# Expert tiles shared by two experts: 22 tiles of routed rows instead of 25

## The chip, the cores and the metric

The kernel runs on one core of a Trainium2 chip (trn2). The metric is the device time of one execution in microseconds (us). TensorE is called PE in the profile, its weight loads PEld, VectorE DVE, ScalarE ACT, GpSimd POOL, and SyncE, which issues most transfers, SP. A measurement here is the median of a few executions.

## The reference

The program is one layer of a small vision tower: 32 images of 36 patches, that is 1152 tokens of width 256. After a patch embedding, a sigmoid attention and a layer norm comes the part that matters here, a mixture of 8 experts with hidden width 352, of which each token uses two:

```python
scores = jax.nn.softmax(xf @ gate_w.T, axis=-1)
_, idx = lax.top_k(scores + gate_b, 2)
w = jnp.take_along_axis(scores, idx, axis=-1)          # weights of the two experts
h = silu((x @ w1[e] + b1[e]) * (x @ w3[e] + b3[e]))    # per token, for both its experts e
y = sum over the two of w * (h @ w2[e] + b2[e])
z = the same expert form with shared weights sw1, sw3, sw2
out = layernorm(x + y + z)
```

All tensors are float32. The routed work is 1152 x 2 = 2304 rows, each to be multiplied with its own expert's weights.

## The kernel before, in words

**Routing.** For each token VectorE finds its two experts and, with counts that TensorE forms by a product with a triangular matrix, the place of each of the 2304 rows in a list sorted by expert (`find_slots`). Each expert's part of the list is rounded up to whole tiles of 128 rows, so the list has at most (2304 - 8) // 128 + 8 = 25 tiles (`R`), and each tile belongs to one expert, whose number is in `eid` (`find_experts`). The list of tokens by place is made by 18 small matrix products (`slot_tokens`), from which `find_tokens` makes the rows to gather.

**Tiles.** All 25 tiles are always computed. GpSimd gathers the 128 rows of a tile from DRAM by an indirect transfer (`gather`, two buffers), and TensorE works through `step(r)`: `up(r)` multiplies the tile with w3 (float32) and with w1, `x_transpose(r + 1)` and `hid_transpose(r - 1)` turn the next tile's rows and the previous tile's hidden values, and `down(r - 2)` multiplies with w2. The w1 product is made of three products of a rounded type (fp32r): x_hi with w1_lo, x_hi with w1_hi, x_lo with w1_hi, where hi and lo are the rounded part and the rest. A float32 product is two instructions in the trace, one of fp32r is one. Weights of all experts lie in SBUF and are addressed by the expert's number, which each engine reads from `eid` into a register (`value_load`). w1 itself is no longer in SBUF as float32 at this time, only its two parts.

**The others.** VectorE's `gate(r)` adds the biases b1 and b3 to the two products (line 932, `up1` and `up3`), makes the rest x_lo of the next tile (line 923), and multiplies (line 942). ScalarE takes the transposed values out of PSUM and applies the silu (line 711). VectorE's `keep_y` takes the result out, and GpSimd scatters it to DRAM (`y_rows`). Every order is written by hand and held by semaphores; TensorE, VectorE and ScalarE run tiles 4 to 23 as a loop of two tiles, and tile 24 behind it. At the end SP fetches the scattered rows of each token, and the sums and the last layer norm follow.

**Around the routing.** While VectorE routes, TensorE computes the shared expert (`shared_up`, `shared_down`), whose gates (line 960) and sums (line 966) stand in VectorE's queue between the parts of the routing: `shared_gate(4)` behind `find_slots`, `keep_shared(1)` behind `find_experts` and `find_rows`.

## Time and profile before

| | us |
|---|---|
| median of 3 runs (lowest, highest) | 222.99 (222.53, 223.34) |
| the profiled execution, its own time | 223.68 |
| its span in the trace | 221.9 |
| TensorE busy | 207.5 (93%) |
| VectorE busy | 126.2 (57%) |
| ScalarE busy | 106.4 (48%) |
| GpSimd busy | 92.2 (42%) |

The profiled execution took 1.78 us more than its span, for what lies outside of the trace, and 0.69 us more than the median. A share of busy time is a mean over stages: embedding to about 27 us, attention to 63, routing beside the shared expert to 98, the 25 tiles to 200, and the final sums. The chain of waits follows the end of the program back to what released each piece, so that what it names is what set the time.

### The profile page before, as it was taken

The numbers are of one execution on the slowest core, as the hardware profiler recorded it, in microseconds if no ns is written. First come the engines' busy times: TensorE is split into PE (matmuls) and PEld (weight loads), VectorE is DVE, ScalarE is ACT, GpSimd is POOL, SyncE is SP. The second block draws the span as 40 slices with busy tenths as digits, with TensorE's granted clock in tenths as the row PEclk, the third lists the DMA queues.
The fourth block names the chain that finished last, engine by engine and source line by source line (L and its number), as shares of the span: only waits on it lengthen the run. The fifth ranks groups of instructions, "written<-read, shape, count | busy, mean of one in ns | idle before, by whom it ended". The sixth has DMA issues, their size and how long they took to land.

```text
span 221.9 us, 5675 instructions
## 1 busy us (share of the span) xinstructions
PE 207.5 (93%) x1834; PEld 166.3 (75%) x1835; DVE 126.2 (57%) x366; ACT 106.4 (48%) x241; POOL 92.2 (42%) x132
## 2 busy tenths in 40 slices
PE   8889989998999999999999999999999999999770
PEld 7889866776766557776888888888888888887550
DVE  2789445454448879745464654645646556341672
ACT  5857697665562533144673443444435444321041
POOL 7700297666671000322355444554554533331061
PEclk9999999999999999999999999999999999999995
DMA  6999736565448860100122222122122221012934
GB/s 185 357 372 369 245 85 183 140 173 154 133 135 278 277 242 0 47 27 24 47 74 72 71 58 81 50 71 71 49 69 71 61 81 47 24 70 75 324 124 146
DMA packets 20103, 28.63 MB, mean 129 GB/s; under 512 B 2002, under 2 KB 16563, under 8 KB 20083
## 3 DMA queue, kind: packets, MB, share of 16 engines
q1 hardware_dynamic: 17684, 21.82, 30.4%
q0 software_dynamic: 2400, 6.56, 9.6%
q8 instruction: 12, 0.20, 0.4%
q14 instruction: 7, 0.06, 0.1%
HBM read 22.74 MB, written 5.64 MB: 128 GB/s over the span
## 4 chain that ended last, share of the span: by engine, by line
PE 68%; issue 9%; POOL 9%; DVE 7%; DMA 3%; ACT 1%; SPq 0%; DVEq 0%; POOLq 0%
PE ps_hi L1271 15%; PE ps_lo L1239 13%; PE ps_lo L1297 6%; PE ps_lo L1249 4%; PE ps_hi L1316 4%; PE ps_lo L1243 4%; PE ps_lo L1245 4%; PE ps_hi L1258 4%; POOL w_lo L517 3%; PE ps_hi L1189 3%; PE ps_lo L1164 2%; PE ps_hi L1227 2%; DMA yg<-y_rows 2%; PE ps_hi L1174 2%; PE ps_hi L1215 2%
## 5 line engine op out<-in xcount | busy, mean ns | idle before, releaser
L537 POOL DMA_INDIRECT xg<-h_rows,idx x25 | 24.4, 975 | 57.8 <-PE ps_hi L1227 36.7
L932 DVE TENSOR_TENSOR work<-ps_lo,scratch 128x352 f32<-128x352 f32 x50 | 23.9, 520 | 42.2 <-PE ps_lo L1249 42.2
L1271 PE MATMUL ps_hi<-w2s,hidT 128*128 x150 | 36.4, 380 | 0.0
L545 POOL DMA_INDIRECT y_rows<-yb,dest x25 | 24.7, 986 | 25.6 <-DVE yb L949 25.6
L1239 PE MATMUL ps_lo<-w3s,xT 128*128 x100 | 33.8, 459 | 0.4 <-ACT xT L703 0.4
L1271 PEld LDWEIGHTS ps_hi<-w2s,hidT 128*128 128x128 f32 x150 | 26.8, 191 | 2.7
L703 ACT ACTIVATE xT<-ps_hi 128x256 f32<-128x256 f32 x25 | 9.6, 382 | 36.1 <-PE ps_hi L1227 36.1
L1297 PE MATMUL ps_lo<-h1T,sw 128*128 128x384 f32 (+1 forms) x72 | 25.5, 493 | 0.3 <-DVE work L960 0.3
L598 ACT ACTIVATE scratch<-ps_lo 36x576 f32<-36x576 f32 x32 | 20.6, 645 | 10.5 <-PE ps_lo L1164 10.0
L1239 PEld LDWEIGHTS ps_lo<-w3s,xT 128*128 128x128 f32 x100 | 18.7, 189 | 7.2 <-issue 0.6
L1243 PE MATMUL ps_lo<-w_lo,x_hi 128*128 x50 | 22.8, 457 | 0.0
L711 ACT ACTIVATE work<-work 128x352 f32<-128x352 f32 x25 | 12.4, 496 | 16.1 <-DVE work L942 16.1
L1297 PEld LDWEIGHTS ps_lo<-h1T,sw 128*128 128x128 f32 (+1 forms) x72 | 12.4, 181 | 8.4 <-issue 3.0
L1245 PE MATMUL ps_lo<-w_hi,x_hi 128*128 x50 | 16.0, 321 | 0.0
L517 POOL TENSOR_TENSOR w_lo<-w1s,w_hi 128x352 fp32r<-128x352 f32 x16 | 14.5, 939 | 0.1
L827 DVE TENSOR_TENSOR scratch<-ps_hi,small_t 128x128 f32<-128x128 f32 x32 | 7.7, 282 | 10.2 <-PE ps_hi L1174 10.2
L667 ACT ACTIVATE work<-ps_lo,small_t 128x384 f32<-128x384 f32 (+1 forms) x9 | 5.2, 578 | 17.2 <-PE ps_lo L1297 17.2
L942 DVE TENSOR_TENSOR work<-work 128x352 f32<-128x352 f32 x25 | 13.0, 519 | 0.2
L949 DVE COPY yb<-ps_hi 128x256 f32<-128x256 f32 x25 | 10.5, 422 | 3.4 <-PE ps_hi L1271 3.4
L1258 PE MATMUL ps_hi<-ident,work 128*128 128x128 f32 (+1 forms) x75 | 12.3, 273 | 0.0
L1189 PE MATMUL ps_hi<-scratch 128*32 128x72 f32 x512 | 11.4, 229 | 0.8 <-ACT scratch L598 0.6
L1249 PE MATMUL ps_lo<-w_hi,x_lo 128*128 x50 | 12.2, 325 | 0.0
(187 smaller groups left out, 413.6 us busy)
## 6 DMA issues: line engine op xcount, KB each, us to landing
w1s<-in_w SPq DMA_DIRECT2D x8, 352.0 KB, 9.1
w3s<-in_w SPq DMA_DIRECT2D x8, 352.0 KB
scratch<-in_b SPq DMA_DIRECT2D x2, 1408.0 KB, 9.0
yg<-y_rows SPq DMA_DIRECT2D x9, 256.0 KB, 5.3
w2s<-in_w SPq DMA_DIRECT2D x8, 256.0 KB
wp<-in_wp_T SPq DMA_DIRECT2D x2, 864.0 KB, 8.1
wp<-in_wp_T SPq DMA_DIRECT2D x6, 272.0 KB, 4.6
h_rows<-resid SPq DMA_DIRECT2D x9, 128.0 KB, 2.1
```

The costliest lines, as they stand in the source:

```text
L517: nc.gpsimd.tensor_tensor(w1_lo[:, at], w1s[:, at], w1_hi[:, at], ALU.subtract).then_inc(w1_lo_ready, 1)
L537: nc.gpsimd.indirect_dma_start(out=xg[:, r % 2, :], out_offset=None, in_=h1_dram, in_offset=bass.IndirectOffsetOnAxis(ap=idx[:, r:r + 1], ...
L545: nc.gpsimd.indirect_dma_start(out=y_dram, out_offset=bass.IndirectOffsetOnAxis(ap=dest[:, r:r + 1], axis=0), in_=yb[:, r % 2, :], in_offs ...
L598: nc.scalar.activation(att[u][keys, :, queries].rearrange("k (p x) q -> k p x q", p=PAIRS), ps_lo[keys, PAIRS * u:PAIRS * (u + 1), 0:C * H ...
L932: v.tensor_tensor(dst, ps_lo[:, u * 2 + i, 0:HID], b13[:, bass.ds(e * H2 + i * HID, HID)], ALU.add).then_inc(done, 1)
L1239: mm(ps_lo[:, u * 2 + 1, 0:HID], xT[:, u, c * P:(c + 1) * P], w3s[:, c, bass.ds(e * HID, HID)], start=(c == 0), stop=(c == C - 1))
L1243: mm(ps_lo[:, u * 2, 0:HID], x_hi[:, u, c * P:(c + 1) * P], w1_lo[:, bass.ds(e * C * HID + c * HID, HID)], start=(c == 0), stop=False)
L1245: mm(ps_lo[:, u * 2, 0:HID], x_hi[:, u, c * P:(c + 1) * P], w1_hi[:, bass.ds(e * C * HID + c * HID, HID)], start=False, stop=False)
L1249: last = mm(ps_lo[:, u * 2, 0:HID], x_lo[:, u, c * P:(c + 1) * P], w1_hi[:, bass.ds(e * C * HID + c * HID, HID)], start=False, stop=(c == ...
L1258: last = nc.tensor.transpose(ps_hi[0:m, 1, j * P:(j + 1) * P], hid[:, u, s:s + m], ident[:, :])
L1271: last = mm(routed_y_bank(r), hidT[0:m, u, j, :], w2s[0:m, j, bass.ds(e * D, D)], start=(j == 0), stop=(j == NHC - 1))
L1297: last = mm(ps_lo[0:rows, 2 * u + j, 0:GT], sw13[:, c, at:at + rows], h1T[:, c, g * GT:(g + 1) * GT], start=(c == 0), stop=(c == C - 1))
```

## The change

Each expert's rows are now rounded up to halves of 64 rows. Rows that fill whole tiles of 128 go to at most 18 pure tiles; an expert's last half, if it has an odd number of them, goes into one half of one of four mixed tiles, so that a mixed tile holds rows of two experts. At most (2304 - 8) // 64 + 8 = 43 halves give 22 tiles (`R`). The mixed tiles stand at positions 5, 9, 13 and 17 (`MIX_POS`); in `eid` partitions 0 to 63 hold the expert of a tile's first half and partitions 64 to 127 that of its second.

- TensorE multiplies a mixed tile in two column halves: output rows 0 to 63 with one expert's weights and rows 64 to 127 with the other's, both over all 128 rows of the array. w1 is used there as one float32 product, from `mix_w1`, in place of the three fp32r ones.
- SP brings the weights that are needed for that (w1 of both experts and w3 of the second from DRAM, w2 of the second from its place in SBUF) into `mix_w1`, `mix_w3` and `mix_w2`, in space of `resid` and `h1T` that is no longer used, 1.06 MB from DRAM and 0.35 MB from SBUF for each mixed tile. The loads for a mixed tile wait until the one before it has been multiplied.
- VectorE reads a second expert number in a mixed tile, behind the wait for the product, adds the second expert's biases to all rows, waits for that, and adds the first expert's to rows 0 to 63. The biases of all experts lie in SBUF (`b13`), as before.
- VectorE's `find_slots` and `find_experts` have the arithmetic of the halves.
- The loops of TensorE and VectorE are over four tiles, four times, for tiles 4 to 19; ScalarE's stays a loop of two. Tiles 20 and 21 stand behind the loops.

```diff
-    R = (TOP * TOK - E) // P + E
+    HALF = P // 2
+    R = -(-((TOP * TOK - E) // HALF + E) // 2)
+    MIXES = E // 2
+    PURE = R - MIXES
+    LOOP0, BODY, MIX_AT = 4, 4, 1
+    LOOP1 = LOOP0 + BODY * MIXES
+    MIX_POS = [LOOP0 + BODY * i + MIX_AT for i in range(MIXES)]
...
+            sp.wait_ge(eid_ready, 1)
+            sp.wait_ge(weights_loaded, 16 * (3 * E + 1))
+            for i, n in enumerate(MIX_POS):
+                own = sp.value_load(eid[0:1, n:n + 1], min_val=0, max_val=E - 1)
+                e = sp.value_load(eid[HALF:HALF + 1, n:n + 1], min_val=0, max_val=E - 1)
+                if i:
+                    sp.wait_ge(mm1_done, MIX_POS[i - 1] + 1)
+                else:
+                    sp.wait_ge(h1_stored, 16 * NT)
+                    sp.wait_ge(y_ready, SF)
+                    sp.wait_ge(sup_done, UNITS - 1)
+                for at, w, x in ((mix_w1[:, 0], w1, own), (mix_w1[:, 1], w1, e), (mix_w3, w3, e)):
+                    sp.dma_start(at, w[bass.ds(x, 1)].rearrange("o (c p) n -> p (o c) n", p=P)).then_inc(mix_up_loaded, 16)
+                if i:
+                    sp.wait_ge(mm2_done, SF + MIX_POS[i - 1] + 1)
+                sp.dma_start(mix_w2[:, 0:NHC - 1, :], w2s[:, 0:NHC - 1, bass.ds(e * D, D)]).then_inc(mix_down_loaded, 16)
+                sp.dma_start(mix_w2[0:TAIL + 1, NHC - 1, :],
+                             w2s[0:TAIL + 1, NHC - 1, bass.ds(e * D, D)]).then_inc(mix_down_loaded, 16)
...
-            def gate(r, u):
+            def gate(r, u, mixed=False):
                 e = dve.value_load(eid[0:1, bass.ds(r, 1)], min_val=0, max_val=E - 1)
                 dve.wait_ge(mm1_done, r + 1)
                 if not isinstance(r, int) or r >= 1:
                     dve.wait_ge(gated_ready, r)
+                if mixed:
+                    other = dve.value_load(eid[HALF:HALF + 1, bass.ds(r, 1)], min_val=0, max_val=E - 1)
+                    for i, dst in enumerate((up1, up3)):
+                        v.tensor_tensor(dst, ps_lo[:, u * 2 + i, 0:HID], b13[:, bass.ds(other * H2 + i * HID, HID)],
+                                        ALU.add).then_inc(other_ready, 1)
+                    dve.wait_ge(other_ready, 2 * (r // BODY) if isinstance(r, int) else (r - MIX_AT) // 2)
                 for i, (dst, done) in enumerate(((up1, up1_ready), (up3, up3_ready))):
-                    v.tensor_tensor(dst, ps_lo[:, u * 2 + i, 0:HID], b13[:, bass.ds(e * H2 + i * HID, HID)],
-                                    ALU.add).then_inc(done, 1)
+                    rows = slice(0, HALF if mixed else P)
+                    v.tensor_tensor(dst[rows, :], ps_lo[rows, u * 2 + i, 0:HID],
+                                    b13[rows, bass.ds(e * H2 + i * HID, HID)], ALU.add).then_inc(done, 1)
...
+                def halves(bank, c, own, other):
+                    for at, w in ((0, own), (HALF, other)):
+                        last = mm(ps_lo[at:at + HALF, bank, 0:HID], xT[:, u, c * P + at:c * P + at + HALF], w,
+                                  start=(c == 0), stop=(c == C - 1))
+                    return last
+
+                if mixed is not None:
+                    pe.wait_ge(mix_up_loaded, mixed * 12)
+                    for c in range(C):
+                        halves(u * 2 + 1, c, w3s[:, c, bass.ds(e * HID, HID)], mix_w3[:, c, :])
+                    for c in range(C):
+                        last = halves(u * 2, c, mix_w1[:, 0, c, :], mix_w1[:, 1, c, :])
+                    last.then_inc(mm1_done, 1)
+                    return
...
+                if mixed is not None:
+                    pe.wait_ge(mix_down_loaded, mixed * 8)
                 for j, m in enumerate(ROWS):
-                    last = mm(routed_y_bank(r), hidT[0:m, u, j, :], w2s[0:m, j, bass.ds(e * D, D)],
-                              start=(j == 0), stop=(j == NHC - 1))
+                    own, start, stop = w2s[0:m, j, bass.ds(e * D, D)], j == 0, j == NHC - 1
+                    if mixed is None:
+                        last = mm(routed_y_bank(r), hidT[0:m, u, j, :], own, start=start, stop=stop)
+                    else:
+                        mm(routed_y_bank(r)[0:HALF, :], hidT[0:m, u, j, 0:HALF], own, start=start, stop=stop)
+                        last = mm(routed_y_bank(r)[HALF:P, :], hidT[0:m, u, j, HALF:P], mix_w2[0:m, j, :],
+                                  start=start, stop=stop)
...
-            with pe.Fori(LOOP0, LOOP1 - 1, 2) as r:
-                step(r, 0)
-                step(r + 1, 1)
+            with pe.Fori(LOOP0, LOOP1 - BODY + 1, BODY) as r:
+                for k in range(BODY):
+                    step(r + k, k % 2, r if k == MIX_AT else None, r if k == MIX_AT + 2 else None)
```

TensorE, `up` of one tile in the loop before (a row is line, operation, output <- inputs, output shape; rows that only compute addresses are left out; `w_lo` and `w_hi` are the two parts of w1):

```order
L1239 MATMUL ps_lo<-w3s,xT 128x352
L1239 MATMUL ps_lo<-w3s,xT 128x352
L1243 MATMUL ps_lo<-w_lo,x_hi 128x352
L1245 MATMUL ps_lo<-w_hi,x_hi 128x352
L1243 MATMUL ps_lo<-w_lo,x_hi 128x352
L1245 MATMUL ps_lo<-w_hi,x_hi 128x352
L1249 MATMUL ps_lo<-w_hi,x_lo 128x352 x2
```

TensorE, `up` of a mixed tile now (`h1T` and `resid` hold the loaded weights):

```order
L1305 MATMUL ps_lo<-w3s,xT 64x352
L1305 MATMUL ps_lo<-h1T,xT 64x352
L1305 MATMUL ps_lo<-w3s,xT 64x352
L1305 MATMUL ps_lo<-h1T,xT 64x352
L1305 MATMUL ps_lo<-resid,xT 64x352 x4
```

Four float32 products of half the output rows each for w3 and four for w1 stand where two float32 and six fp32r products stood.

VectorE, `gate` of one tile in the loop before:

```order
L927 ISA
L927 TENSOR_LOAD eid
L927 ISA x2
L932 TENSOR_TENSOR work<-ps_lo,scratch 128x352
L932 TENSOR_TENSOR work<-ps_lo,scratch 128x352
L923 TENSOR_TENSOR x_lo<-xT,x_hi 128x256
L942 TENSOR_TENSOR work<-work 128x352
```

VectorE, `gate` of a mixed tile now, from behind the wait for the product (the first read of `eid` is ahead of it, as before):

```order
L978 ISA
L978 TENSOR_LOAD eid
L978 ISA x2
L980 TENSOR_TENSOR work<-ps_lo,scratch 128x352
L980 TENSOR_TENSOR work<-ps_lo,scratch 128x352
L985 TENSOR_TENSOR work<-ps_lo,scratch 64x352
L985 TENSOR_TENSOR work<-ps_lo,scratch 64x352
L969 TENSOR_TENSOR x_lo<-xT,x_hi 128x256
L995 TENSOR_TENSOR work<-work 128x352
```

A second read of `eid` and two adds over all rows have come ahead of the two adds, which have 64 rows now.

VectorE, the head of `find_slots` before:

```order
L976 TENSOR_SCALAR count_i<-ps_hi 128x8
L977 TENSOR_SCALAR room<-count_i 128x8
L978 TENSOR_TENSOR cmp_c<-room,tri_i 128x64
L980 TENSOR_REDUCE sstart<-cmp_c 128x8
L981 TENSOR_TENSOR place<-ps_hi,sstart 128x72
```

VectorE, the same place now:

```order
L1029 TENSOR_SCALAR count_i<-ps_hi 128x8
L1030 TENSOR_SCALAR room<-count_i 128x8
L1031 TENSOR_SCALAR room<-count_i 128x8
L1032 TENSOR_TENSOR scratch<-room,tri_i 128x128
L1034 TENSOR_REDUCE sstart<-scratch 128x16
L1036 TENSOR_TENSOR tend<-sstart,room 128x16
L1037 TENSOR_SCALAR mixed_at<-tend 128x1
L1038 SCALAR_TENSOR_TENSOR jump<-sstart,mixed_at,tend 128x8
L1040 TENSOR_TENSOR scratch<-ps_hi,room 128x72
L1042 TENSOR_TENSOR place<-ps_hi,sstart 128x72
L1044 TENSOR_TENSOR scratch<-scratch,jump 128x72
L1046 TENSOR_TENSOR place<-place,scratch 128x72
```

Five small operations have become twelve, and two of the old ones are twice as wide.

## Rows read from the trace of the kernel before

**Rows 1.** The page: span, and TensorE's busy us (share) x instructions.

```profile
span 221.9 us, 5675 instructions
...
PE 207.5 (93%) x1834; PEld 166.3 (75%) x1835; DVE 126.2 (57%) x366; ACT 106.4 (48%) x241; POOL 92.2 (42%) x132
```

**Rows 2.** Two stretches: length; busy PE, PEld, DVE, ACT, POOL; clock, DMA share, GB/s.

```profile
79.00:98.40 19.40, 19.01 (x93) 13.38 (x92) 15.05 (x60) 5.39 (x11) 3.15 (x3) 1.00 0.16 56
112.14:192.00 79.86, 79.86 (x421) 67.75 (x421) 43.93 (x101) 36.28 (x106) 37.32 (x39) 1.00 0.21 64
```

**Rows 3.** Chain of waits, one tile: start us, us, what.

```profile
148.09 1.18 PE ps_lo L1239 x4
...
150.23 0.22 PE ps_hi L1227 x2
150.45 0.33 PE ps_hi L1258 x3
150.77 1.30 PE ps_hi L1271 x6
```

**Rows 4.** Timeline, same tile: start us, us, engine, line; [idle before <-releaser].

```profile
146.38 0.96 DVE L932 TENSOR_TENSOR work<-ps_lo,scratch 128x352 f32<-128x352 f32 x2 [1.83 <-PE ps_lo L1249]
...
147.36 0.43 DVE L923 TENSOR_TENSOR x_lo<-xT,x_hi 128x256 fp32r<-128x256 f32 x1
...
147.70 0.52 DVE L942 TENSOR_TENSOR work<-work 128x352 f32<-128x352 f32 x1
...
148.33 0.50 ACT L711 ACTIVATE work<-work 128x352 f32<-128x352 f32 x1 [0.57 <-DVE work L942]
...
150.18 0.34 PEld L1258 LDWEIGHTS ps_hi<-ident,work 128*128 128x128 f32 x3
```

**Rows 5.** Chain of waits in the attention stage, small matmuls side by side.

```profile
59.00 0.49 PE ps_lo L1164 x16
...
60.08 0.64 PE ps_hi L1189 x32
```

**Rows 6.** Weight loads of line 1189: duration ns min/median/max.

```profile
L1189 PEld LDWEIGHTS ps_hi<-scratch x512: 105/110/111, 28.7 to 65.1; 128*32 128x32 f32 x171
```

**Rows 7.** All instructions of line 927, VectorE's queue: duration ns min/median/max.

```profile
L927 DVEq FUSED_REGOPS  x35: 46/190/206, 100.1 to 192.6; - x35
L927 DVEq TENSOR_LOAD <-eid x25: 300/306/550, 99.5 to 192.2; - x25
```

**Rows 8.** Timeline, VectorE in the routing stage.

```profile
76.39 0.29 DVE L905 TENSOR_TENSOR scratch<-scratch,tri_i 128x128 f32<-128x128 f32 x1
...
79.80 0.17 DVE L976 TENSOR_SCALAR count_i<-ps_hi 128x8 int32<-128x8 f32 x1 [0.28 <-PE ps_hi L1332]
...
80.72 0.23 DVE L981 TENSOR_TENSOR place<-ps_hi,sstart 128x72 f32<-128x72 f32 x1
80.99 0.31 DVE L983 TENSOR_TENSOR tmp<-hot,place 128x144 f32<-128x144 f32 x1
...
82.25 0.62 DVE L990 TENSOR_TENSOR scratch<-iota_row,slot_hi 128x450 bf16<-128x450 int32 x1
...
89.85 0.37 DVE L999 TENSOR_TENSOR scratch<-tile_at,tend 128x200 f32<-128x200 f32 x1
```

**Rows 9.** Timeline, routing stage: where TensorE follows VectorE closely.

```profile
83.70 0.61 DVE L960 SCALAR_TENSOR_TENSOR work<-ps_lo,small_t,work 128x384 f32<-128x384 f32 x1
...
84.66 2.34 PEld L1297 LDWEIGHTS ps_lo<-h1T,sw 128*128 128x128 f32 x8
...
92.34 0.75 DVE L966 TENSOR_TENSOR acc<-ps_hi,resid 128x256 f32<-128x256 f32 x2
93.04 2.68 PEld L1316 LDWEIGHTS ps_hi<-w2s,hsT 128*128 128x128 f32 x12
```

**Rows 10.** DMA issues: KB each, median us from issue to landing.

```profile
scratch<-in_b SPq DMA_DIRECT2D x2, 1408.0 KB, 9.0
...
xg<-h_rows,idx POOLq DMA_INDIRECT x25, 3.0
```

More of the change, by code:

```diff
@@ L50, in vit_layer @@
     DT = 3
-    R = (TOP * TOK - E) // P + E
+    HALF = P // 2
[5 more added lines that the diff above has]
+    MIX_POS = [LOOP0 + BODY * i + MIX_AT for i in range(MIXES)]
+    PURE_POS = [n for n in range(R) if n not in MIX_POS]
+    SLOT = [PURE + MIX_POS.index(n) if n in MIX_POS else PURE_POS.index(n) for n in range(R)]
     MIXED = (0, 1, 4)
@@ L793, in _ @@
             v.tensor_scalar(own_head[:, :], iota_f[:, 0:HPP], head_f[:, :], None, ALU.is_equal)
[L794 removed]
+            link(v.tensor_scalar(half_at[:, :], part[:, :], -HALF, None, ALU.bitwise_and))
+            link(v.tensor_copy(half_at_f[:, :], half_at[:, :]))
+            bodies = tile_at[:, LOOP0:LOOP1].rearrange("p (i k) -> p i k", k=BODY)
+            pure = iota_f[:, LOOP0:LOOP0 + (BODY - 1) * MIXES].rearrange("p (i k) -> p i k", k=BODY - 1)
+            for at, slots in ((tile_at[:, 0:LOOP0], iota_f[:, 0:LOOP0]),
+                              (bodies[:, :, 0:MIX_AT], pure[:, :, 0:MIX_AT]),
+                              (bodies[:, :, MIX_AT], iota_f[:, PURE:R]),
+                              (bodies[:, :, MIX_AT + 1:BODY], pure[:, :, MIX_AT:BODY - 1]),
+                              (tile_at[:, LOOP1:R], iota_f[:, LOOP1 - MIXES:PURE])):
+                v.tensor_scalar(at, slots, float(P), half_at_f[:, :], ALU.mult, ALU.add)
             for k in range(TOP):
@@ L966, in keep_shared, with step @@
                 v.tensor_tensor(acc[:, t, :], y_bank(t), resid[:, t, :], ALU.add).then_inc(y_ready, 1)
-            def step(r, u):
-                gate(r, u)
+            def step(r, u, mixed=False):
+                gate(r, u, mixed)
                 if not isinstance(r, int) or r >= 2:
@@ new lines, in find_slots @@
+                link(v.scalar_tensor_tensor(out=jump[:, :], in0=sstart[:, 1, :], scalar=mixed_at[:, :],
+                                            in1=tend[:, 0, :], op0=ALU.add, op1=ALU.subtract))
+                v.tensor_tensor(over[:, :, :], before_own, room[:, 0, :].unsqueeze(1).broadcast_to([P, NT, E]),
+                                ALU.is_ge)
+                link(v.tensor_tensor(place[:, :, :], before_own,
+                                     sstart[:, 0, :].unsqueeze(1).broadcast_to([P, NT, E]), ALU.add))
@@ L983, in find_slots @@
+                link(v.tensor_tensor(over[:, :, :], over[:, :, :],
+                                     jump[:, :].unsqueeze(1).broadcast_to([P, NT, E]), ALU.mult))
+                link(v.tensor_tensor(place[:, :, :], place[:, :, :], over[:, :, :], ALU.add))
                 link(v.tensor_tensor(tmp[:, :, :, :], hot[:, :, :, :],
@@ L1259, in hid_transpose, with down @@
                 last.then_inc(htr_done, 1)
-            def down(r, u):
+            def down(r, u, mixed=None):
                 e = pe.value_load(eid[0:1, bass.ds(r, 1)], min_val=0, max_val=E - 1)
@@ L1425, in _ @@
                 step(r, r % 2)
-            with pe.Fori(LOOP0, LOOP1 - 1, 2) as r:
-                step(r, 0)
-                step(r + 1, 1)
+            with pe.Fori(LOOP0, LOOP1 - BODY + 1, BODY) as r:
+                for k in range(BODY):
+                    step(r + k, k % 2, r if k == MIX_AT else None, r if k == MIX_AT + 2 else None)
             for r in range(LOOP1, R):
```

73 lines of the change are left out of this document (43 added, 30 removed).

## The prediction

> **What bounds the kernel now.** I read the page first. The span is 221.9 us and TensorE is busy for 207.5 of it, 93% [rows 1]. That share is a mean, so the stages come next: from 112.14 to 192.00 TensorE is busy for all of 79.86 us, VectorE for 43.93 and GpSimd for 37.32, at a granted clock of 1.00 [rows 2]. In this stretch stand tiles 4 to 23, which makes 79.86 / 20 = 3.99 us per tile. The chain of waits, read third, says the same from the other end: within a tile it never leaves TensorE [rows 3]. The two w3 products, four instructions, take 1.18 us, the six w1 products last from 149.27 to 150.23, 0.96 us, then the two transposes 0.22, three more 0.33 and the w2 product 1.30. The sum is 3.99. So in the tiles a microsecond less of TensorE's work is a microsecond less of time, until something else is late. In the routing stage the matter is less simple: TensorE is busy for 19.01 of 19.40 us, but VectorE for 15.05 [rows 2], and TensorE follows it closely at some places, which the timeline must show.
>
> **Three tiles less.** 25 tiles become 22, all of them computed in either kernel, and a pure tile has the same instructions as before: 3 x 3.99 = 12.0 us less. The three gathers and scatters that go with them were hidden. What runs behind the last tile stays as it was.
>
> **A mixed tile on TensorE.** Before, `up` takes 1.18 + 0.96 = 2.14 us and `down` 1.30. Four w3 instructions of 352 columns in 1.18 us are 0.295 us each. The mixed `up` has 8 products of two instructions, 16 x 0.295 = 4.72 us one after another, and `down` 12 instructions of 1.30 / 6 = 0.217, 2.60 us. If the column halves run fully side by side, it is half of that, 2.36 and 1.30, and a mixed tile costs only 2.36 - 2.14 = 0.22 us more than a pure one. If they run one after another, it costs 2.58 + 1.30 = 3.88 more.
>
> The trace has no product on halves of 128 x 64, but it has two near kinds in the attention stage. The scores (line 1164) stand on four quarters of 64 x 64: 16 instructions of 144 columns, each 0.295 x 144 / 352 = 0.121 us long, 1.93 us in a row, take 0.49 [rows 5], which is 3.9 at once, 98% of four. The attention products (line 1189) stand on four strips of 32 output rows over all 128 rows of the array: 32 instructions of 72 columns, 32 x 0.060 = 1.93 us, take 0.64 us [rows 5], 3.0 at once, 75% of four. Both have the order that the mixed tile has, two instructions for one place and then two for the next, so this order does not by itself keep the places from running together. I take 90% of two, nearer to the 64-wide rows, and keep 75% and 100% as bounds: `up` 2.36 / 0.9 = 2.62 (+0.48), `down` 1.44 (+0.14), 0.62 more per mixed tile, and 4 x 0.62 = 2.5 us. The bounds are 4 x 0.22 = 0.9 us and, with 3.15 and 1.73, 4 x 1.44 = 5.8 us.
>
> The Trainium skill (TensorE: Matmul & The Clock Gate, Part 3: Packing small matmuls — row/col tiling) gives a speed-up of 2.38 for three column tiles, 79% of three; by that share, as an estimate, a mixed tile would cost about 1.2 us more than a pure one and the forecast would be about 2.3 us higher. The trace stands on both sides of it, with 75% and 98%.
>
> **A mixed tile on VectorE.** What hides VectorE's work is TensorE's next tile. Before, the two bias adds start at 146.38, the product of the two at 147.70, the silu runs from 148.33 to 148.83, and TensorE's `hid_transpose` asks for it at 150.18 [rows 4]: 1.35 us to spare. In a mixed tile two more adds come ahead, 0.98 us (146.38 to 147.36, where the next operation begins [rows 4]; I take 64 partitions to cost as much as 128), and the second read of `eid`. That read stands behind the wait for the product, so nothing hides it, while the first one stands ahead of it. It takes 0.306 and its address arithmetic 0.19 us [rows 7]; 0.50 with hardly any bound below, since it can't start early. With some 0.1 us for the wait on the first two adds and for the address behind it, the chain is 1.6 us longer, against 1.35: TensorE waits 0.25 us in the tile behind each mixed one, 4 x 0.25 = 1.0 us. Behind the `gate` in VectorE's queue stand the next tile's x_lo and `keep_y`. x_lo runs from 147.36 to 147.79 before [rows 4] and is needed for the last two of the six w1 products, 0.32 us ahead of 150.23 [rows 3]: it would be ready at about 149.4, needed at 149.9. `keep_y` begins behind the product, at 148.2 (147.70 + 0.52), would come at about 149.8, and is needed done by the next `down`, at 150.77 [rows 3]. Both are just in time. Bounds: nothing (no stall, if the arithmetic overlaps), and 0.5 us per tile with a read of 0.550 [rows 7], 2.0 us. ScalarE and GpSimd have no more work per tile than before.
>
> **Routing.** From `count_i` at 79.80 to `tmp` at 80.99 VectorE needs 1.19 us for five operations [rows 8]. Now there are twelve, each waiting for the one before it but for two. Small ones come every 0.20 us, those of 72 columns every 0.27 (80.72 to 80.99), those of 128 columns take 0.29 (line 905) and 0.32 with the wait [rows 8]: six small ones (1.2), two of 128 (0.64) and four of 72 (1.05), 2.9 us, 1.7 more. The three operations of 450 columns behind them, the first of them 0.62 [rows 8], have 396 now and give back about 0.2. `find_slots` so ends 1.5 us later. Behind it in the queue stands `shared_gate(4)`, done at 84.31, and TensorE loads weights for what needs it at 84.66 [rows 9], so 0.35 us are to spare and TensorE is 1.15 us late. `find_experts` compares 352 instead of 200 columns and sums them: 200 cost 0.37 and 450 cost 0.62 [rows 8], so 0.15 us more in each, 0.3. Then `keep_shared(1)`, which starts at 92.34 and ends at about 92.75 before, is 1.8 us late, and TensorE asks for it at 93.04 [rows 9]: 0.3 us to spare, so TensorE is 1.5 us late in all. From there on VectorE waits for TensorE and catches up. The routing costs 1.5 us, with bounds of 0.9 (if only half of the added waits show) and 2.2. The five small operations that build `tile_at` in the embedding, in place of one, cost nothing as far as VectorE waits there for ScalarE; without that cover it would be up to 1.0 us (six more operations, of 0.17 to 0.20 each at most), which I leave to the bounds.
>
> **The weights of mixed tiles.** 1.06 MB from DRAM and 0.35 MB within SBUF are issued by SP, which has nothing else to do between 80 and 200 us, so that no queue is moved. The nearest row is the pair of bias loads, 2.8 MB landing 9.0 us after issue [rows 10]; in proportion 1.06 MB would take 3.4 us, and at most 9.0. Between the product of one mixed tile and the start of the next lie three tiles and the rest of one, 3 x 3.99 + 1.85 = 13.8 us. The first set has five tiles. I cost it at nothing. The gathers share the 16 DMA engines with it, at a share of 0.21 now [rows 2]; a gather lands 3.0 us after its issue [rows 10] and its tile is wanted about 7 us after issue, so it can bear a delay of 3.4.
>
> **The sum.** -12.0 + 2.5 + 1.0 + 1.5 = -7.0 us. The profiled execution, 223.68 us (span 221.9 and 1.78 around it), would become 216.7; it was 0.69 above the median of 222.99, from which I forecast 216.0. With the lower bounds it is -12.0 + 0.9 + 0 + 0.9 = -10.2, 212.8; with the upper ones -12.0 + 5.8 + 2.0 + 2.2 = -2.0, 221.0.
>
> **Rivals.**
>
> *Halves one after another.* The 3.88 us of above in four tiles are 15.5, and -12.0 + 15.5 + 1.0 + 1.5 = +6.0, 229.0 us, slower than before. It decides from (12.0 - 2.5) / 4 = 2.4 us per mixed tile on. For it speaks that no row has halves of 64 over the full depth; against it that four strips of full depth run three at once [rows 5].
>
> *Weight loads that lie bare.* A mixed tile has 28 half-wide loads, and if TensorE could not load one half while the other runs, each would stand in the way: at the 0.110 us of a 32-wide load [rows 6] 3.1 us per tile, with the 0.22 above 13.2 in all, and +3.7, 226.7 us. Against it: 32 such loads and their products take 0.64 us together [rows 5], while 32 x 0.110 is 3.5. The Trainium skill (the same page and section) has the rule that a weight load overlaps with matmuls in flight only where the row group differs, and both halves have the same one; by that rule this is what comes, and rows 5 and 6 speak against it.
>
> *Transfers in the way.* If the mixed tile's loads hold up the gathers or scatters around them by 1 to 2 us beyond their cover, four times, or one load misses its tile, 3 to 6 us of the gain are gone: 219 to 222, about 220.5. For it speaks that a load begins when the gather of the next tile but one does; against it the sums above.
>
> *The change doesn't save tiles.* 43 halves need 22 tiles whatever the routing, and TensorE's row order has them, so I give this nothing.
>
> **Chances.** The forecast with its bounds 0.72, transfers 0.12, halves one after another 0.09, bare loads 0.04, and 0.03 for something that leaves the time about as it was. A measurement tells 0.3%, 0.7 us, from no change. Transfers could end on either side of that, mostly on the faster: faster 0.83, same 0.03, slower 0.14. The forecast's own range is 212.8 to 221.0; with the near end of the transfers it is 212.8 to 221.2, and what is left out is mostly the two slow cases.
>
> **What would show it.** 18 tiles of 3.99 us remain in the chain. A mixed `up` of 2.4 to 2.9 us and a mixed `down` of 1.3 to 1.6 show the halves side by side; 4.7 and 2.6 show them in a row. Weight loads of the mixed lines with idle time of the matmuls before them would show bare loads. The wait of `hid_transpose` for the silu, 0.25 us behind each mixed tile, and none elsewhere. `keep_shared(1)` starting at about 94.1 us instead of 92.34, and the first tile 1.5 us later than before. No wait of TensorE for a transfer between the first tile and the last. The forecast is wrong if the halves share less than 60% or if VectorE's chain in a mixed tile is over 2 us longer.

## The result and the profile after

The changed kernel takes 220.34 us (median of 4 runs, 219.82 to 220.75); the kernel before, on the same chip, 223.17 (4 runs, 222.53 to 223.57). The ratio is 0.987, with a 95% interval from 0.984 to 0.990: 2.8 us faster, where 7.0 were forecast. The two profiled executions differ by 3.4 (223.68 and 220.25), as the one before lay 0.5 above its median. The page of the changed kernel, its head and its TensorE row, to be laid beside [rows 1]:

```profile
span 218.5 us, 5545 instructions
...
PE 201.1 (92%) x1819; PEld 151.0 (69%) x1820; DVE 125.1 (57%) x372; ACT 101.6 (46%) x226; POOL 87.9 (40%) x126
```

TensorE is busy for 6.4 us less, but the span is only 3.4 us shorter: 3 us more of it are idle. To see where, cut each trace at the first w3 product of the first tile and at that of the last one. Two stretches, of before and then of after (length; busy PE, PEld, DVE, ACT, POOL; clock, DMA share, GB/s):

```profile
98.32:191.84 93.52, 93.13 (x489) 78.53 (x488) 51.73 (x118) 43.91 (x129) 42.02 (x43) 1.00 0.20 62
```

```profile
99.63:188.72 89.09, 86.50 (x474) 63.75 (x473) 48.51 (x111) 38.79 (x114) 37.48 (x37) 1.00 0.38 121
```

The stretch has become 4.43 us shorter, and begins 1.31 us later. TensorE idled 0.39 us in it before and idles 2.59 now, at the same granted clock. That understates the waits, since the row of a product reaches past the start of the next one. The tiles tell more. TensorE's time by tiles, from one tile's first w3 product to the next one's:

| | before | after |
|---|---|---|
| tiles 0, 1, 2, 3 | 2.16, 3.41, 4.09, 3.99 | 2.16, 3.75, 4.09, 3.99 |
| each tile from 4 on | 3.99 | |
| tile 4, ahead of the first mixed tile | | 4.10 |
| mixed tile 5 (9, 13, 17: 4.42 to 4.43) | | 4.42 |
| tile 6 behind it (10, 14, 18: 4.94 to 4.95) | | 4.91 |
| tile 7, with `down` of the mixed one (11, 15, 19: 4.22 to 4.23) | | 4.23 |
| tile 8 (12, 16: 4.18 to 4.20) | | 4.18 |
| tile 20, the last but one | 3.99 | 4.10 |

So the 17 tiles from 4 to 20 take 75.10 us where 17 x 3.99 = 67.8 would be without mixed tiles: 7.3 us, of which 4 x 0.94 = 3.8 stand in the tile behind each mixed one, and 3.5 in the others. Three tiles fewer give 12.0, tile 1 takes 0.34, the routing 1.31, and what runs behind the last tile gives back 0.3: -12.0 + 7.3 + 0.3 + 1.3 - 0.3 = -3.4, the difference of the spans.

The timeline of the changed kernel shows the tile behind the mixed one. First the end of the mixed product and what VectorE makes of it (start, us, engine, line; in brackets the idle time before and what ended it):

```profile
118.95 1.35 PE L1305 MATMUL ps_lo<-resid,xT 128*64 128x352 f32 x8
...
120.23 0.44 PE L1292 MATMUL ps_hi<-ident,xg 128*128 128x128 f32 x2
...
121.41 0.96 DVE L980 TENSOR_TENSOR work<-ps_lo,scratch 128x352 f32<-128x352 f32 x2 [3.06 <-issue]
...
122.51 0.95 DVE L985 TENSOR_TENSOR work<-ps_lo,scratch 64x352 f32<-64x352 f32 x2
...
123.71 0.51 DVE L995 TENSOR_TENSOR work<-work 128x352 f32<-128x352 f32 x1
...
124.26 0.50 ACT L748 ACTIVATE work<-work 128x352 f32<-128x352 f32 x1 [2.28 <-DVE work L995]
...
124.80 0.30 PEld L1337 LDWEIGHTS ps_hi<-ident,work 128*128 128x128 f32 x3 [0.38 <-ACT work L748]
...
125.65 1.16 PEld L1354 LDWEIGHTS ps_hi<-w2s,hidT 128*128 128x128 f32 x6 [0.55 <-issue]
```

The mixed product ends at about 120.3, yet the first add starts at 121.41 and VectorE's idle time before it is ended by "issue", that is by nothing another engine did: it is the second read of `eid` with its arithmetic, 1.1 us. Then TensorE waits twice. 0.38 us go to the silu, which is late. The 0.55 behind it are again "issue": `down` begins with a read of `eid` of TensorE's own, which stands behind the wait for the silu. In a pure tile the silu is early, and that read is done while the products of the tile still run (in tile 3 it takes 0.30 us at 110.8, and the products last until 111.77); here TensorE has nothing left to run. The reads themselves, in the sequencers' queues of VectorE and TensorE (ns min/median/max, first and last start):

```profile
L978 DVEq FUSED_REGOPS  x8: 64/127/190, 120.4 to 174.3; - x8
L978 DVEq TENSOR_LOAD <-eid x4: 526/530/532, 120.5 to 173.8; - x4
```

```profile
L1341 PEldq TENSOR_LOAD <-eid x22: 296/302/317, 107.0 to 193.5; - x22
```

The second number of a mixed tile, in partition 64, takes 0.53 us to read, where 0.306 is the median of the reads before [rows 7].

The table of waits over the tiles (waiter, releaser: us in total, times, longest) gives the sums:

```profile
DVE work L980 <- issue: 12.2, 4, 3.1
PEld ps_lo L1305 <- issue: 5.0, 28, 0.3
...
PEld ps_hi L1354 <- issue: 2.3, 4, 0.6
PEld ps_hi L1292 <- issue: 2.2, 4, 0.5
PEld ps_hi L1337 <- ACT work L748: 1.7, 5, 0.4
...
PE ps_lo L1318 <- ACT xT L740: 0.7, 1, 0.7
```

PEld's 5.0 us at L1305, inside the mixed products, are idle time of the weight loads alone: the products run on above them.

The halves within a mixed tile run side by side. Four rows of its w3 product, two pairs:

```profile
118.06 0.46 PE L1305 MATMUL ps_lo<-w3s,xT 128*64 x1
...
118.07 0.46 PE L1305 MATMUL ps_lo<-h1T,xT 128*64 128x352 f32 x1
...
118.36 0.46 PE L1305 MATMUL ps_lo<-w3s,xT 128*64 x1
...
118.36 0.46 PE L1305 MATMUL ps_lo<-h1T,xT 128*64 128x352 f32 x1
```

A pair starts every 0.295 us, the pace of one full-width instruction.

### The profile page after: what moved, and what is told of

Same layout as the page of the kernel before. It is cut to its first block and busy times, and to the rows that moved or that the text cites. A ratio compares the mean times of both kernels' runs of the same rounds, so it can differ in the third digit from the quotient of the medians.

```text
span 218.5 us, 5545 instructions
## 1 busy us (share of the span) xinstructions
PE 201.1 (92%) x1819; PEld 151.0 (69%) x1820; DVE 125.1 (57%) x372; ACT 101.6 (46%) x226; POOL 87.9 (40%) x126
## 5 line engine op out<-in xcount | busy, mean ns | idle before, releaser
L985 DVE TENSOR_TENSOR work<-ps_lo,scratch 128x352 f32<-128x352 f32 (+1 forms) x44 | 21.0, 519 | 25.5 <-PE ps_lo L1328 23.7
L582 POOL DMA_INDIRECT y_rows<-yb,dest x22 | 21.7, 986 | 30.9 <-DVE yb L1002 21.2
L1354 PE MATMUL ps_hi<-w2s,hidT 128*128 (+1 forms) x108 | 26.6, 383 | 1.3 <-issue 1.3
L1318 PE MATMUL ps_lo<-w3s,xT 128*128 x72 | 24.8, 466 | 0.7 <-ACT xT L740 0.7
L1354 PEld LDWEIGHTS ps_hi<-w2s,hidT 128*128 128x128 f32 (+1 forms) x108 | 19.3, 190 | 4.2 <-issue 2.3
L1318 PEld LDWEIGHTS ps_lo<-w3s,xT 128*128 128x128 f32 x72 | 13.1, 188 | 7.0 <-issue 2.5
L1322 PE MATMUL ps_lo<-w_lo,x_hi 128*128 x36 | 16.4, 456 | 0.0
L1324 PE MATMUL ps_lo<-w_hi,x_hi 128*128 x36 | 11.5, 321 | 0.0
L995 DVE TENSOR_TENSOR work<-work 128x352 f32<-128x352 f32 x22 | 11.4, 518 | 0.2
L1254 PEld LDWEIGHTS ps_hi<-scratch 128*32 128x32 f32 x512 | 8.6, 109 | 3.8 <-issue 3.8
```

Source lines behind the costliest of these rows:

```text
L582: nc.gpsimd.indirect_dma_start(out=y_dram, out_offset=bass.IndirectOffsetOnAxis(ap=dest[:, SLOT[r]:SLOT[r] + 1], axis=0), in_=yb[:, r % 2, ...
L985: v.tensor_tensor(dst[rows, :], ps_lo[rows, u * 2 + i, 0:HID], b13[rows, bass.ds(e * H2 + i * HID, HID)], ALU.add).then_inc(done, 1)
L1254: last = mm(ps_hi[32 * g:32 * g + 32, 0, c * TT:(c + 1) * TT], vt[u][:, h * 32:(h + 1) * 32], att[u][:, (p * C + c) * HPP + a, :], start=( ...
L1318: mm(ps_lo[:, u * 2 + 1, 0:HID], xT[:, u, c * P:(c + 1) * P], w3s[:, c, bass.ds(e * HID, HID)], start=(c == 0), stop=(c == C - 1))
L1322: mm(ps_lo[:, u * 2, 0:HID], x_hi[:, u, c * P:(c + 1) * P], w1_lo[:, bass.ds(e * C * HID + c * HID, HID)], start=(c == 0), stop=False)
L1324: mm(ps_lo[:, u * 2, 0:HID], x_hi[:, u, c * P:(c + 1) * P], w1_hi[:, bass.ds(e * C * HID + c * HID, HID)], start=False, stop=False)
```

## The experiments

Each kernel is the changed one with the edit shown, and is compared with the kernel before by runs taken together with it (medians 222.67, 222.97 and 222.89 us in three such groups). "The tile behind" is tile 6.

### a_hoist: VectorE's second read ahead of the wait

```diff
                 e = dve.value_load(eid[0:1, bass.ds(r, 1)], min_val=0, max_val=E - 1)
+                if mixed:
+                    other = dve.value_load(eid[HALF:HALF + 1, bass.ds(r, 1)], min_val=0, max_val=E - 1)
                 dve.wait_ge(mm1_done, r + 1)
...
-                    other = dve.value_load(eid[HALF:HALF + 1, bass.ds(r, 1)], min_val=0, max_val=E - 1)
```

> The changed kernel, with VectorE's second read of eid in a mixed tile moved ahead of its wait for the product. Theory 1 (VectorE's chain sets the tile behind each mixed one: it took 4.91 to 4.95 us instead of 3.99, since the read and its arithmetic cost about 1.0 us behind the wait and the silu comes 0.3 to 0.4 us too late): the read is hidden, the tile behind a mixed one goes back to 3.99 to 4.1 us, and the time falls by about 3.6 us, to 216.7. Rival (TensorE's switching from halves to full width costs the time, or the transfers): the tile behind stays near 4.9 and the time within 1 us of 220.3.

Measured: 216.13 us, ratio 0.968 (0.963 to 0.972). The tile behind goes from 4.91 to 4.00 us, and no other tile changes by more than 0.1. The same places of its timeline, the product's end here at about 120.2:

```profile
120.39 0.95 DVE L981 TENSOR_TENSOR work<-ps_lo,scratch 128x352 f32<-128x352 f32 x2 [2.12 <-PE ps_lo L1306]
...
121.49 0.95 DVE L986 TENSOR_TENSOR work<-ps_lo,scratch 64x352 f32<-64x352 f32 x2
...
123.24 0.50 ACT L748 ACTIVATE work<-work 128x352 f32<-128x352 f32 x1 [1.34 <-DVE work L996]
...
124.32 0.34 PEld L1338 LDWEIGHTS ps_hi<-ident,work 128*128 128x128 f32 x3
```

The idle time before the first add is now ended by TensorE's product, the silu is done at 123.74, and TensorE's load at 124.32 has no wait before it. The read takes as long as ever (0.53 us), now beside TensorE's work. Two more adds alone, without the read, cost nothing: the silu is done 0.58 us before TensorE asks.

### b_down and h_both: TensorE's read for `down` ahead of the transposes

```diff
-            def down(r, u, mixed=None):
-                e = pe.value_load(eid[0:1, bass.ds(r, 1)], min_val=0, max_val=E - 1)
+            def down(r, u, mixed=None, e=None):
...
+                e = None
+                if not isinstance(r, int) or r >= 2:
+                    e = pe.value_load(eid[0:1, bass.ds(r - 2, 1)], min_val=0, max_val=E - 1)
```

The second hunk stands in `step`, ahead of the transposes. b_down has this edit alone, h_both has it and that of a_hoist.

> The changed kernel with TensorE's read of the expert's number for down moved ahead of the transposes; VectorE's late read stays. Theory 2: of the 0.93 us that the tile behind a mixed one is longer, 0.3 to 0.4 is TensorE's wait for the silu and 0.5 the read for down, which can only start when that wait is over; so these four tiles go from 4.93 to about 4.4 us and the time falls by about 2 us, to 218.3. Rival: the whole 0.93 is the wait for the silu, and nothing changes.

> As the run before, and TensorE reads the expert's number for down ahead of the transposes instead of behind them. Theory 1: the read is exposed only where TensorE has waited for the silu, so with the wait gone this adds nothing: 216.7, within 0.5 us of the run before. Rival: TensorE's register reads cost something in each tile, also the pure ones; then it is faster by another 1 us or more.

Measured: b_down 217.80 us, ratio 0.977 (0.974 to 0.980), the tile behind 4.37; h_both 216.47, ratio 0.972 (0.966 to 0.978), the tile behind 4.00 as in a_hoist. So the 0.92 us of the tile behind are 0.54 of TensorE's exposed read and 0.38 of the late silu, the two waits of the timeline; and with the silu as early as in a_hoist, the place of TensorE's read doesn't matter. One cause, the late chain, makes both.

### j_ownfirst: the first expert's adds ahead of the second read

```diff
+                rows = slice(0, HALF if mixed else P)
+                for i, (dst, done) in enumerate(((up1, up1_ready), (up3, up3_ready))):
+                    v.tensor_tensor(dst[rows, :], ...)            # first expert, rows 0 to 63
                 if mixed:
                     other = dve.value_load(...)
-                        v.tensor_tensor(dst, ...)
+                        v.tensor_tensor(dst[HALF:P, :], ...)      # second expert, rows 64 to 127
```

> The changed kernel with VectorE's adds of a mixed tile on disjoint rows: first the first expert's biases on rows 0 to 63, then the read of eid, then the second expert's on rows 64 to 127. The four adds and the late read stay. If the read runs beside the adds, the silu is in time and the tile behind a mixed one is 4.0 to 4.2 us, about 3 us less in all, 217.3. If the read waits for the adds, it costs as much as before and the time stays within 1 us of 220.3.

Measured: 217.82 us, ratio 0.978 (0.975 to 0.980), the tile behind 4.34. Between the two pairs of adds VectorE idles only 0.27 us:

```profile
121.03 0.95 DVE L979 TENSOR_TENSOR work<-ps_lo,scratch 64x352 f32<-64x352 f32 x2 [2.11 <-PE ps_lo L1305]
122.24 0.97 DVE L984 TENSOR_TENSOR work<-ps_lo,scratch 64x352 f32<-64x352 f32 x2 [0.27 <-issue]
...
124.23 0.50 ACT L748 ACTIVATE work<-work 128x352 f32<-128x352 f32 x1 [1.70 <-DVE work L995]
...
124.96 0.34 PEld L1337 LDWEIGHTS ps_hi<-ident,work 128*128 128x128 f32 x3
...
125.63 1.16 PEld L1354 LDWEIGHTS ps_hi<-w2s,hidT 128*128 128x128 f32 x6 [0.33 <-issue]
```

The sequencer reads on while the adds run, so most of the 1.1 us is hidden behind 0.95 us of work. It is what stands ahead of a read that decides its price.

The expected 4.0 to 4.2 us were missed, and the last three rows show by what. The silu is done at 124.73 and the transposes don't wait for it, but w2's loads still start late: TensorE's read for `down` can begin only when the silu is done. From the silu's end to the start of w2's product it takes 0.89 to 0.91 us here, in the changed kernel (124.76 to 125.65) and in c_full. So a silu that is in time for the transposes can be too late for `down`. In a_hoist 123.74 + 0.89 = 124.63 is just ahead of w2's product at 124.75.

### c_full: mixed tiles at full width

```diff
-                        halves(u * 2 + 1, c, w3s[:, c, bass.ds(e * HID, HID)], mix_w3[:, c, :])
-                        last = halves(u * 2, c, mix_w1[:, 0, c, :], mix_w1[:, 1, c, :])
+                            last = mm(ps_lo[:, bank, 0:HID], xT[:, u, c * P:(c + 1) * P], w[c],
+                                      start=(c == 0), stop=(c == C - 1))
...
-                    if mixed is None:
+                    if True:
```

> The changed kernel with the products of a mixed tile at full width with the first expert's weights alone, float32 for w1, so that the second expert's weights are left out of the products; transfers, waits and VectorE's work stay. Theory 1: halves ran side by side at 0.295 us per pair, as fast as full width, and what they cost over full width is only the change of tile shape at their ends, 0.2 to 0.6 us per mixed tile, so the time falls by 1 to 2.5 us, to 218 to 219.3; the tile behind a mixed one stays at about 4.9. Rival (halves are free): the same time within 0.5 us.

Measured, with the second expert's weights left out: 217.89 us, ratio 0.977 (0.973 to 0.982). Its mixed tile on TensorE:

```profile
117.65 1.35 PE L1308 MATMUL ps_lo<-w3s,xT 128*128 x4
118.83 1.35 PE L1308 MATMUL ps_lo<-resid,xT 128*128 128x352 f32 x4
120.02 0.38 PE L1292 MATMUL ps_hi<-ident,xg 128*128 128x128 f32 x2
...
121.86 1.35 PE L1313 MATMUL ps_lo<-w3s,xT 128*128 x4
```

The w3 and w1 products take 1.18 and 1.19 us, and the tile 4.21: 0.22 more than a pure one, for w1 as one float32 product. Tiles 4, 7 and 8 take 4.01, 4.00 and 3.99. The tile behind takes 5.06, more than in the changed kernel: VectorE's chain is as late, and TensorE comes to wait for it sooner. So of the 0.87 us per mixed tile that the halves and w1 cost together, 0.65 is the halves' price, and it is spread over the tiles in which the width changes, from 128 columns to 64 and back, once for `up` and once for `down`: four changes, 0.16 us each on average. The rows of the changed kernel at two of them:

```profile
117.71 0.13 PEld L1305 LDWEIGHTS ps_lo<-w3s,xT 128*64 128x64 f32 x1 [0.33 <-issue]
...
120.23 0.20 PEld L1292 LDWEIGHTS ps_hi<-ident,xg 128*128 128x128 f32 x2 [0.55 <-issue]
120.23 0.44 PE L1292 MATMUL ps_hi<-ident,xg 128*128 128x128 f32 x2
```

At a change the load and its product start at the same time: the load didn't run ahead of the products before it, as those of the next transposes and of w2 do in the same trace. The Trainium skill (TensorE: Matmul & The Clock Gate, Part 3: Packing small matmuls — row/col tiling) says that a weight load overlaps with matmuls in flight only where the row group differs. All halves have the same row group, and inside a mixed tile the trace doesn't agree: if every one of 28 loads of 0.14 us stood bare, that would be 3.9 us per tile, and it is 0.65 in all. Only at the four changes of width does a load wait as by the rule; full-width loads of the same row group run ahead too (w2's first load at 120.73, its product at 120.83). Why a change of width holds the load back was not tried.

### e_serial and n_group8: the same products, half by half

e_serial multiplies one half's w3 (four instructions), then the other's, then w1 likewise, and in `down` one half's six and then the other's. n_group8 puts eight instructions of one half (w3 and w1) ahead of eight of the other, in `up` alone. In e_serial:

```diff
-                    for c in range(C):
-                        halves(u * 2 + 1, c, w3s[:, c, bass.ds(e * HID, HID)], mix_w3[:, c, :])
+                        for at, w in ((0, own), (HALF, other)):
+                            for c in range(C):
+                                last = mm(ps_lo[at:at + HALF, bank, 0:HID], xT[:, u, c * P + at:c * P + at + HALF],
+                                          w[c], start=(c == 0), stop=(c == C - 1))
```

> The changed kernel with the products of a mixed tile ordered half by half (all of rows 0 to 63 of a matrix, then all of rows 64 to 127) in place of alternating. If products start in order and only neighbours on different halves overlap, up has 13 slots of 0.295 us instead of 8 (+1.5) and down 11 of 0.217 instead of 6 (+1.1): 2.6 us more in each mixed tile, 10 in all, 230 us. If TensorE ran halves side by side whatever their order, the time would stay at 220.3.

> The changed kernel with the 16 instructions of a mixed up in two groups: eight for rows 0 to 63, then eight for rows 64 to 127. In groups of four TensorE overlapped the halves fully (4.47 us per mixed tile), in groups of six down lost 0.48 us, about two slots. That fits a look ahead of four instructions to the other half: with groups of eight, four slots of 0.295 us more, 5.6 us per mixed tile, 4.7 us in all, 225. If the depth is larger and down lost its 0.48 in another way, the mixed tile stays near 4.5 and the time near 220.5; if nothing overlapped in such groups, 6.5 us and 228.6.

Measured: e_serial 222.47 us, ratio 1.002 (0.999 to 1.005). That is 2.1 more than the changed kernel and far from the 230 expected of products in strict order. Its mixed tile has 4.47 us (+0.05) and the tile with the mixed `down` 4.71 (+0.48). Its first w3 instructions, and then the start of `down`:

```profile
117.95 0.51 PE L1316 MATMUL ps_lo<-w3s,xT 128*64 x1
...
117.96 0.51 PE L1316 MATMUL ps_lo<-h1T,xT 128*64 128x352 f32 x1
...
130.12 0.86 PE L1358 MATMUL ps_hi<-w2s,hidT 128*64 x3
...
130.60 0.43 PE L1358 MATMUL ps_hi<-h1T,hidT 128*64 128x256 f32 x1
```

The product with `h1T` is the fifth in the program and starts with the first. In `down` it is the seventh, and starts with the third. n_group8: 225.28 us, ratio 1.011 (1.004 to 1.018), the mixed tile 5.65 us:

```profile
118.05 1.40 PE L1315 MATMUL ps_lo<-w3s,xT 128*64 x4
...
119.28 0.46 PE L1315 MATMUL ps_lo<-resid,xT 128*64 128x352 f32 x1
...
119.29 0.51 PE L1315 MATMUL ps_lo<-h1T,xT 128*64 128x352 f32 x1
...
120.53 1.35 PE L1315 MATMUL ps_lo<-resid,xT 128*64 128x352 f32 x4
```

The ninth starts with the fifth. All three orders fit one rule: a product starts beside one up to four instructions ahead of it if that one stands on the other column half, and so ahead of those between. Counted with it, `up` in groups of eight has 12 steps of 0.295 us where pairs have 8, 1.18 us more (1.23 measured), and `down` in groups of six 8 steps of 0.217 where pairs have 6, 0.43 more (0.48 measured). The page of the Trainium skill named above says, in the same section, that matmuls start and end strictly in program order; their starts here don't.

### d_noload: no transfers for mixed tiles

```diff
-                for at, w, x in ((mix_w1[:, 0], w1, own), (mix_w1[:, 1], w1, e), (mix_w3, w3, e)):
-                    sp.dma_start(...)
...
-                sp.dma_start(mix_w2[:, 0:NHC - 1, :], ...)
...
-                    pe.wait_ge(mix_up_loaded, mixed * 12)
...
-                    pe.wait_ge(mix_down_loaded, mixed * 8)
```

> The changed kernel without the transfers of the mixed tiles' second weights and without the waits for them; the products read what lies there, so the second expert's rows are not computed with their weights. Theory 1: the transfers are hidden but for the slow register read of 0.72 us in the third tile, which falls behind them: 0.3 us less, about 220.0. Rival (transfers in the way): tiles in the loop get shorter and the time falls by over 1.5 us.

Measured, with the second expert's weights left out: 220.04 us, ratio 0.986 (0.981 to 0.990). Tile 1 takes 3.40 us as before and every other tile what it takes in the changed kernel. TensorE's read of `eid` for `up` in the changed kernel, then in this one:

```profile
L1297 PEldq TENSOR_LOAD <-eid x22: 297/310/723, 98.5 to 186.4; - x22
```

```profile
L1277 PEldq TENSOR_LOAD <-eid x22: 297/306/535, 98.3 to 186.0; - x22
```

The longest one, 0.72 us, starts at 104.3 in the changed kernel, and tile 2 begins late behind it: its input `xT` is done at 105.06, and its first product starts at 105.54, 0.48 us later, where it was 0.14 in the kernel before. So no transfer was waited for, but one slowed a register read that nothing hides. The 0.3 us between the two medians would be too small to tell by themselves; the tiles show where they come from. Gathers and scatters were not held up.

### m_noshift, i_best and k_w2late: towards a faster version

All three have the edit of a_hoist and a new order in the routing: on VectorE `shared_gate(4)` inside `find_slots`, `keep_shared(0)` and `keep_shared(1)` ahead of `weigh` and `find_rows`, and on TensorE `shared_down(1)` ahead of `slot_tokens`. m_noshift has no more; i_best starts the first set of transfers three tiles later; k_w2late delays only its w2 part, which goes from SBUF to SBUF:

```diff
+                else:
+                    sp.wait_ge(mm1_done, 4)
                 sp.dma_start(mix_w2[:, 0:NHC - 1, :], w2s[:, 0:NHC - 1, bass.ds(e * D, D)]).then_inc(mix_down_loaded, 16)
```

> Four edits together, as a faster version: VectorE's read ahead of its wait (3.8 us); the first transfers of weights begin only when the third tile is multiplied, so that TensorE's register read in the third tile is not slowed (0.35 us); in the routing VectorE does shared_gate(4) before the last part of find_slots, keep_shared(0) before weigh and keep_shared(1) before find_rows, and TensorE shared_down(1) before slot_tokens, so that the added operations are covered (about 1.0 us). 220.3 - 5.1 = 215.2; if the routing's cost is the length of VectorE's chain whatever its order, 216.2.

> As the fast version, but with the first mixed tile's transfers where the changed kernel has them, so that only the early read on VectorE and the routing order are left: the fast version lost 0.75 us in tile 4 to register reads of 1.5 to 2.0 us, which fell into its later transfers, and gained 0.35 us in tile 1. This one has 3.8 us in tile 1 and 4.1 in tile 4, and is 0.4 us faster, 215.1.

> As the run before it in this call, but of the first mixed tile's transfers only the w2 part, which goes from SBUF to SBUF, begins when four tiles are multiplied. If it is this part that slows the register reads (0.30 us without transfers, 0.72 to 1.4 us after it began), tile 1 falls from 3.8 to 3.4 us and the reads at 104 to 106 us take 0.3; 214.8. If the weights from DRAM slow them, tile 1 stays at 3.8.

| | us | ratio (95%) | first tile | tile 1 | tile 4 |
|---|---|---|---|---|---|
| m_noshift | 216.24 | 0.970 (0.964 to 0.976) | 98.85 | 3.88 | 4.10 |
| i_best | 215.50 | 0.966 (0.963 to 0.970) | 99.01 | 3.41 | 4.85 |
| k_w2late | 215.46 | 0.969 (0.962 to 0.975) | 98.87 | 3.41 | 4.32 |

The 0.4 us of tile 1 move to tile 4 with the transfers: in i_best 0.75 us, in k_w2late 0.22. TensorE's read for `down` in i_best and in k_w2late:

```profile
L1343 PEldq TENSOR_LOAD <-eid x22: 297/302/1534, 106.4 to 189.5; - x22
```

```profile
L1344 PEldq TENSOR_LOAD <-eid x22: 296/302/1205, 106.2 to 188.9; - x22
```

The 1.21 us are those of a read at 113.5. In k_w2late the loads from DRAM are issued by 101.4 and no read near them is slow; SP issues the two w2 copies like this:

```profile
110.97 0.77 SPq L468 DMA_DIRECT2D h1T<-w2s  x1
111.88 0.77 SPq L469 DMA_DIRECT2D h1T<-w2s  x1
```

So here it is the copy within SBUF that slows the reads: m_noshift, where it is issued at 101.6 beside the same loads from DRAM, has a read of 0.86 us at 103.5, and k_w2late one of 0.31 at the same time. With three kernels within 0.8 us of each other the gain over a_hoist (216.13) is small: k_w2late and i_best are the fastest measured here, 7.2 to 7.4 us below the kernel before by the medians of the runs taken with them. The routing's order gives 1.0 us in the trace: from the start of `shared_down(0)` to the first tile 14.98 us in i_best and in m_noshift, 15.98 in the changed kernel and in a_hoist. Its gain in time is not shown: m_noshift differs from a_hoist by this order alone, and the ratios are 0.970 and 0.968. Nor did m_noshift come out 0.4 us ahead of i_best, as was expected, but 0.7 behind; by the tiles it is 0.26 us ahead, and the rest lies behind the last tile (30.4 us of the span against 29.5), where the edits change nothing.

## Why the prediction was wrong, point by point

**The step that failed is the stall of TensorE behind each mixed tile: 0.25 us was forecast and 0.94 measured, four times, 3.8 us instead of 1.0.** The prediction ended its sum at the silu, and that part was near. Counted from the tile's first product, VectorE's first add comes 0.94 us later than in a_hoist (117.72 to 121.41, against 117.64 to 120.39), where 0.50 was said for the read: it takes 0.53 and not 0.306, and the arithmetic and the issue of the add follow it in a row. From the first add to the silu's end it is 3.35 us (121.41 to 124.76) against 2.45 before (146.38 to 148.83 [rows 4]), 0.90 more, where 1.1 was said. Together 1.84 instead of 1.6; TensorE asks 0.13 us later than forecast (3.93 us behind the first add in a_hoist, 120.39 to 124.32, and 3.80 before, 146.38 to 150.18), so the spare is 1.48 and the silu is 0.36 late, 0.38 in the row. What was missed is what a late silu costs: TensorE's own read for `down` is queued behind that wait, and once TensorE has run dry 0.55 us of it are bare. The prediction named what stands behind VectorE's wait and not what stands behind TensorE's. a_hoist shows that both go with the late chain, b_down takes the two apart.

The 1.35 us to spare were counted to the transposes alone, and `down` has less. It needs the silu 0.89 us before its w2 product starts, and in the kernel before, the timeline of the tile of [rows 4] has that product here (the chain of [rows 3] dates the same start 0.16 later):

```profile
150.61 1.46 PE L1271 MATMUL ps_hi<-w2s,hidT 128*128 x6
```

150.61 - 0.89 - 148.83 leaves 0.89 us to spare, 0.46 less than to the transposes. With the prediction's own 1.6 us of longer chain the stall would have been put at some 0.7 us. With the measured 1.84, and a spare larger by the same 0.13, w2's product is 0.82 us late, and the tile 0.92.

**A mixed tile on TensorE:** 0.62 forecast, 0.87 measured, 3.5 us instead of 2.5, inside the bounds. The halves run side by side as forecast, and the reason given for less than two at once was wrong: within the tile it is 100% of two, and what is lost lies at the four changes of width. 0.22 for w1 was exact.

**Three tiles less:** 12.0 forecast, and tile 3, away from the mixed ones, keeps 3.99 us.

**Routing:** 1.5 forecast, the first tile is 1.31 later. `keep_shared(1)` starts at 94.03, where 94.1 was said:

```profile
94.03 0.75 DVE L1019 TENSOR_TENSOR acc<-ps_hi,resid 128x256 f32<-128x256 f32 x2
```

**Transfers:** costed at nothing. It is true that TensorE waits for none of them, but the first set costs 0.34 us through a register read. The mechanism wasn't among the bounds.

**The rivals:** halves in a row and bare loads are out, by the pairs above, and transfers in the way too. The time, 220.3, is near the 220.5 that the last one gave, but d_noload, without any transfer, takes 220.04.

**The sum** with the measured terms is -12.0 + 3.5 + 3.8 + 1.3 + 0.3 - 0.3 = -3.4 us of span. The terms that missed are +2.8 (stall), +1.0 (width changes) and +0.3 (transfer), less 0.2 of routing and 0.3 behind the last tile. That the time fell inside the range is luck, and comes from bounds for other things: the upper bound of the stall was 2.0 us, and it was 3.8. That a_hoist's 216.13 us is near the forecast of 216.0 is luck too: it takes away the missed wait, but with it the 1.0 us that the forecast had for it.

## What to carry to other kernels

A read of a register from SBUF is free as long as its engine is busy with something ahead of it, and a microsecond behind a wait (0.94 here on VectorE); so put every such read ahead of the wait. In costing an added delay look at everything that stands behind the wait on the waiting engine, and count the spare time to each: 0.38 us of waiting for the silu came to 0.92 in all, and in j_ownfirst no wait for it still cost 0.34. Two column halves of TensorE run side by side at no cost when they alternate; the price is per change of width, so keep products of one width together.

## What the chip did that was not expected

- A product on the other column half starts beside one up to four instructions ahead of it: groups of four still run fully paired, groups of six and eight partly (e_serial, n_group8).
- A change between 128 and 64 weight columns costs 0.16 us on average, with a weight load that isn't loaded ahead.
- The expert number in partition 64 takes VectorE 0.53 us to read, in all four reads of the changed kernel and all four of a_hoist; most reads of partition 0 take 0.30 to 0.33. The partition alone doesn't explain it: VectorE's next read behind each of these, of partition 0, takes 0.53 as well (0.525 to 0.528 in the changed kernel, at 123.8, 141.6, 159.4 and 177.2), and SyncE reads partition 64 in 0.43 us and partition 0 in 0.73 (medians of four). What makes a read long was not tried.
- Around the first copy from SBUF to SBUF some reads of registers take 0.7 to 2.0 us: TensorE's 0.72 and VectorE's 1.43 in the changed kernel, TensorE's 0.86 in m_noshift, TensorE's 0.95, 1.21 and 1.53 in the two versions that delay the copy, and VectorE's in i_best, which is the row below. They start 1.7 to 4.6 us behind the issue of the copy. Others in that time don't: VectorE's takes 0.32 at 112.9 in k_w2late and 0.37 at 104.9 in m_noshift. Around the three later copies of each of these four kernels no read is over 0.57, but from about 1.9 to 4.2 us behind their issue none stands. Without the transfers (d_noload) none is over 0.56. What the copy and the reads share was not settled.

```profile
L974 DVEq TENSOR_LOAD <-eid x22: 300/321/1996, 100.2 to 185.0; - x22
```
